# Token buffers moved onto the projected queries, and the first token load moved ahead of the last residual input

**Profiler page.** How to read it: one execution, slowest core, us unless ns; L and a number is a source line. 1 busy time by engine, 2 the same in 40 slices (tenths; PEclk the granted TensorE clock), 3 DMA queues, 4 the chain that set the end, 5 groups by cost and what they waited for, 6 DMA issues and landing times.

```text
span 1512.7 us, 28953 instructions; the slowest of 8 cores (1499.4 to 1512.7 us)
## 1 busy us (share of the span) xinstructions
PE 1427.1 (94%) x7226; PEld 658.2 (44%) x7226; DVE 1160.7 (77%) x2088; ACT 956.0 (63%) x1427; POOL 654.2 (43%) x1068
## 2 busy tenths in 40 slices
PE   6899999999999977779999999999999999999996
PEld 2444444444444533224444444444444444444444
DVE  1047766738877857889898898898899899898853
ACT  0125544426776537877777777777777777777642
POOL 7001112101112227876665665565656566545311
PEclk9899999999999889999999999999999999999998
DMA  9976888847777782010021021021031030010111
GB/s 130 162 201 208 240 264 252 269 135 236 241 269 256 258 225 84 1 36 1 29 63 57 29 74 47 29 78 43 29 80 41 29 92 29 29 57 29 56 70 43
DMA packets 83669, 170.29 MB, mean 113 GB/s; under 512 B 39040, under 2 KB 41376, under 8 KB 83504
## 3 DMA queue, kind: packets, MB, share of 16 engines
q1 hardware_dynamic: 67056, 128.57, 27.2%
q0 software_dynamic: 16448, 39.87, 11.1%
HBM read 132.72 MB, written 41.96 MB: 115 GB/s over the span
## 4 chain that ended last, share of the span: by engine, by line
PE 75%; DMA 7%; DVE 7%; issue 5%; ACT 3%; POOL 1%; DVEq 1%; SPq 0%; ACTq 0%; POOLq 0%
PE scores L672 27%; PE bank L613 25%; PE scores L476 6%; PE bank L452 5%; PE bank L501 5%; PE bank L440 4%; DMA STA<-w1t 3%; DMA STA<-w2t 2%; DVE F_y L925 2%; ACT F_g L1202 2%; DMA WqB<-wq 1%; DVE misc L816 1%; DMA s_xln<-XS 1%; DMA F_xq<-s_xq 1%; DVE V L724 1%
## 5 line engine op out<-in xcount | busy, mean ns | idle before, releaser
L613 PE MATMUL bank<-F_xq,W1q 128*128 128x512 bf16 (+1 forms) x2048 | 489.2, 383 | 26.5 <-DVE F_hs L916 18.9
L672 PE MATMUL scores<-W2q,F_g 128*128 128x512 fp8e4 x1984 | 463.8, 379 | 4.7 <-ACT F_g L1211 4.7
L1351 POOL TENSOR_TENSOR F_y<-F_y,F_z 128x512 f32<-128x512 f32 (+1 forms) x256 | 349.0, 1363 | 252.0 <-ACT F_z L1190 251.8
L613 PEld LDWEIGHTS bank<-F_xq,W1q 128*128 128x128 fp8e4 x2048 | 199.8, 99 | 281.6 <-issue 54.0
L672 PEld LDWEIGHTS scores<-W2q,F_g 128*128 128x128 bf16 x1984 | 193.7, 98 | 240.4 <-issue 8.1
L1182 ACT ACTIVATE F_y<-F_hs,cols 128x512 f32<-128x512 f32 x256 | 184.4, 720 | 157.0 <-DVE F_hs L916 140.3
L916 DVE TENSOR_TENSOR F_hs<-bank,F_m 128x512 f32<-128x512 f32 (+1 forms) x256 | 175.1, 684 | 67.4 <-PE bank L613 56.8
L1202 ACT ACTIVATE F_g<-F_y,cols 128x512 bf16<-128x512 f32 x256 | 183.9, 719 | 36.6 <-DVE F_y L925 35.3
L925 DVE SCALAR_TENSOR_TENSOR F_y<-F_hs,cols,F_y 128x512 f32<-128x512 f32 (+1 forms) x256 | 191.4, 747 | 1.8 <-POOL F_y L1351 1.6
L1000 DVE TENSOR_TENSOR F_u<-F_g,F_sbc 128x512 int8<-128x512 bf16 x256 | 190.5, 748 | 2.1 <-ACT F_sbc L1218 2.1
L1211 ACT CAST F_g<-F_u 128x512 bf16<-128x512 int8 x256 | 154.6, 605 | 47.1 <-DVE F_u L1000 46.8
(11 more groups left out here) (135 smaller groups left out, 1387.0 us busy)
## 6 DMA issues: line engine op xcount, KB each, us to landing
STA<-w1t SPq DMA_DIRECT2D x64, 512.0 KB, 6.9
STA<-w2t SPq DMA_DIRECT2D x48, 512.0 KB, 6.6
XS<-x SPq DMA_DIRECT2D x32, 512.0 KB, 4.2
s_xln<-XS POOLq DMA_DIRECT2D x32, 512.0 KB, 6.2
F_xt<-s_xln SPq DMA_DIRECT2D x32, 512.0 KB, 3.4
out<-F_xt SPq DMA_DIRECT2D x31, 512.0 KB, 2.6
XT<-xt POOLq DMA_DIRECT2D x32, 256.0 KB, 16.6
s_xq<-XQ POOLq DMA_DIRECT2D x32, 256.0 KB, 6.2
```

Of the source, the lines that this page charges most:

```text
L613: mm = pe.matmul(out=B[4 + (n + 2) % 3][:, 0:w], lhsT=W1q[:, e8, s * 128:(s + 1) * 128], rhs=F_xq[c % 2][:, e8, 512 - w:512], start=(e8 == ...
L672: mm = pe.matmul(out=B[2 * (j % 2) + h][:], lhsT=F_g[:, grow(c, cs), t * 128:(t + 1) * 128], rhs=W2q[:, cs, h * 512:(h + 1) * 512], start= ...
L1351: pool.tensor_tensor(out=y, in0=y, in1=F_z[n % 2][:, a:512], op=ALU.add).then_inc(tap0_done, 1)
```

**Timings so far.**

| what | value |
|---|---|
| median of 3 runs | 1511.26 us |
| the profiled execution's own time | 1514.22 us |
| span of its slowest core (core 4) | 1512.7 us |
| spans of the 8 cores | 1499.4 to 1512.7 us |
| PE busy | 1427.1 us, 94% of the span |
| DVE busy | 1160.7 us, 77% |
| ACT busy | 956.0 us, 63% |
| POOL busy | 654.2 us, 43% |

**Task.**

```python
q = X @ Wq.T + bq ; k = X @ Wk.T + bk ; v = X @ Wv.T + bv      # X: 16 x 2048 x 1024
scores = q @ k.T / sqrt(1024), masked where j > i
attn = softmax(scores, axis=-2)                                # over the queries
x = layernorm(X + attn @ v)
h = act_quant(x) @ weight_quant(w1).T                          # 1024 -> 4096, int8 and ternary
h = silu(depthwise_conv1d(h, conv_w, conv_b))                  # three taps along the tokens
y = act_quant(h) @ weight_quant(w2).T                          # 4096 -> 1024
out = layernorm(x + y)
```

**Change tried.** The token buffers `F_xq` go onto the projected queries' region (`RU`), and the convolution's buffers onto the value weights' (`RWV`). The load of token chunk 0 stands behind the weight tiles of the last row and ahead of that row's residual input; it waits for the scores of 28 rows, and chunk 1 for those of 32. GpSimd's first edge copy waits for the last value projection in place of the last scores. The token load itself, one transposing DMA of 512 tokens and one of the maxima, is as before.

```diff
-    foff = RU
+    foff = RWV
 ...
     F_hs = ...; F_y = ...; F_z0 = ...; F_Mx = ...
-    assert foff <= RG
+    assert foff <= RS
 ...
-    foff = RWV
+    foff = RU
     F_xq = [F_(f"F_xq{i}", [128, ECH, 512], BF16) for i in range(2)]
 ...
+        def load_tokens(c):
+            par = c % 2
+            w = 512 if c < NC - 1 else 511
+            t0 = 512 * c + 1
+            r0 = t0 + w - 512
+            if c < 2:
+                sp.wait_ge(s_mm, (NR - 4, NR)[c])
+            else:
+                sp.wait_ge(w1_mm, HCH * (c - 1))
+                sp.wait_ge(hs_done, HCH * (c - 1))
+            for p in range(2):
+                sp.wait_ge(xq_stored[p], 16 * min(2 * c + 3 - p, NT))
+            sp.wait_ge(m1_stored, 16 if c < 3 else 32)
+            sp.dma_start_transpose(out=F_xq[par][:], in_=s_xq[r0:r0 + 512, :]
+                                   ).then_inc(xq_in[par], 16)
+            sp.dma_start(out=F_m1[par][:, 0:w],
+                         in_=s_m1[t0:t0 + w].partition_broadcast(128)
+                         ).then_inc(m1_in[par], 16)
+
         for I in range(NR):
             for k in range(4):
                 load_weights(4 * I + k)
+            if I == NR - 1:
+                load_tokens(0)
             if I >= 2:
                 load_x(I)
 ...
-            if c == 0:
-                sp.wait_ge(v_mm, 2 * NR)
 ...
-        load_tokens(0)
         load_tokens(1)
 ...
-        pool.wait_ge(s_mm, NR)
+        pool.wait_ge(v_mm, 2 * NR)
         pool.wait_ge(h0_done, 1)
```

**Estimate beforehand.** The bound was TensorE's wait for the first tokens between attention and feed-forward. The slowest core gains about 6 us, core 3 becomes the floor near 1506, so 1511.3 - 5 gave a forecast of 1506.5 us, range 1503 to 1510.5.

**Effect.** About level: a run takes 0.34% more time than it did.

The kernel after takes 1516.57 us (median of 6 executions), beside 1510.73 us for the kernel before on the same chip, a ratio of 1.0034 with the interval 1.0021 to 1.0047. Beside the experiments, on another occasion, the same kernel again took 1.0026 (1.0012 to 1.0041) of the kernel before. One of these six ran at a lower clock (1610.65 us; the median of the other five is 1515.81); such cores and executions are left out of every ratio and of the medians and means that follow, but for one of the kernel before (1528.93 us) that the ratios of the first three experiments still count.

What follows compares the result with a forecast made beforehand.

Steps and rivals of the forecast that it cites:

- What bounds the seam: Between attention rows and feed-forward: TensorE idles 7.53 us for the first token block, held by SyncE's instruction order.
- Exchanging the regions is free: Token buffers on the projected queries' region: the load asks only for row 27's scores, long done; no cost counted.
- The floor of about 6 us from the last value product to ScalarE's first tap: Slowest core's seam: value products end at 552.84 us, ScalarE's first tap can start at about 558.9.
- The landing time of the moved load: Token load behind the last weight tile: issued about 539.4, lands near 550.3 after 10.9 us, ahead of TensorE's 552.84.
- The delay of the store and the input: Store releasing the last row's residual input, sharing DMA engines with the transpose: 1 to 2 us of delay allowed.
- The size of the gain: Whole kernel: slowest core gains about 6 us, core 3 about 2; the median falls by 5 us from 1511.3.
- The strongest way to the other side: At the seam, transpose crowds store and residual input; VectorE gets the last row about 11 us late: 1516 us, chance 0.07.

Runs made afterwards that it cites:

- the first three experiments: Against the kernel before: exchanged regions with the load in its old place, 0.999; the change with residual input in its own buffer, 0.9998; with a plain first copy, 0.9969.

**Why the prediction was wrong.**

The main cause of the slower time is that the transposing token load, moved ahead of the last residual input, runs among the last four weight tiles (2 MB) on the same queue: of the four, two were still in flight when it was issued on five cores, three on one and all four on two, the slowest among these, where before the change all had landed. There it becomes slow itself and slows the store beside it. It landed 16.3 us after its issue in place of 11.3, and the store on which the last residual input waits was released after 12.8 us in place of 5.7 (means of the 8 cores). The input that the store releases then set the end of the stretch: on every core, in both profiles of the changed kernel, ScalarE's first tap of the convolution, with which the common remainder of 948 us begins, came 4.9 us after that input had landed. With those four tiles cut to an eighth and the load still in the early place, the landing took 10.8 us and the release 7.9 us, and the kernel ran at 0.9968 of the time before (0.9951 to 0.9985) in place of 1.0026. So it is among the full tiles that the early load is slow; how much the smaller tiles, which leave a part of the weights unloaded, save by themselves no run shows.

Point by point:

- **What bounds the seam: right.** I held that TensorE's idle time behind the last value product is the wait for the first token block, bound by the order of SyncE's instructions. With a plain copy of the same bytes issued early, which leaves the tokens in the wrong order, that wait was gone on every core and the kernel took 0.9969 of the time before, with an interval (0.9923 to 1.0015) that reaches above 1; with the smaller weight tiles it was gone too, at 0.9968.
- **Exchanging the regions is free: right.** With the regions exchanged and the load in its old place the mean span of the cores was 1502.5 us, beside 1502.2 (uncertain by 0.9).
- **The floor of about 6 us from the last value product to ScalarE's first tap: right.** Where tokens and residual input were both in time, cores showed 6.3 us (four of the eight with the smaller weight tiles). What sets it is the last row's statistics and GpSimd's edge copy behind them.
- **The landing time of the moved load: wrong, and the first of the two steps that failed.** The load was to land 10.9 us after its issue and to be there ahead of TensorE. I carried over the 10.9 us landing and the 6.02 us hold of SyncE from the old place, where the weight tiles had landed before the load was issued. On the slowest core they became 21.5 and 13.4 us. So although the load was issued some 8 us earlier against the last value product, the tokens came only 2.8 us earlier on the mean (a wait of 3.5 us in place of 6.2).
- **The delay of the store and the input: wrong by size, and the step that set the time of the changed kernel.** For the store whose landing releases the last residual input I allowed 1 to 2 us of delay; it was 7.1 us (12.8 less 5.7). VectorE, which had never waited for that input, now waits 6.3 us on the mean and 10.55 us on the slowest core, and both its dequantisation of the first feed-forward group and the row statistics, behind which GpSimd's edge copy stands, follow that wait in program order. The edge copy came last and released the first tap on all eight cores. On seven of eight cores the input was issued when the store had landed, well after SyncE was free, so it was the contention and not the order in the queue that held it. On the eighth the two times fell together.
- **But curing that wait alone would not have saved the forecast.** With the input in a buffer of its own, waiting for no store and issued ahead of the tokens, VectorE's wait went altogether, while the transpose landed after 17.9 us, three cores waited over 11 us for it, and the mean span stayed 3.4 us above that of the kernel before.
- **The size of the gain had the two sizes held: not shown.** I had 5 us. With the four tiles cut to an eighth, which restores the landing and most of the release, the ratio is 0.32% below the kernel before, the medians 3.4 us (1511.1 beside 1514.5) and the mean spans 2.7 us, and part of that may be the smaller tiles' own. I took TensorE's idle time for what a core could gain. On cores 0, 3 and 5 of the kernel before, VectorE's first dequantisation waited for the maxima, which are loaded behind the tokens (4.9 us on core 3), so core 3, for which I had a gain of 2 us, stood 3.8 us above the floor of 6.3.
- **The strongest way to the other side** was named with its mechanism (the transpose crowds the store and the residual input) and with 1516 us, which is close to what happened (1516.57 us; VectorE waited 10.55 us for the input on the slowest core), and got a chance of 0.07. That the weight tiles are needed for it was not in it. The profile before held the warning: on its slowest core, from 536.0 to 552.9 us, the DMA engines were 73% busy at 223 GB/s, and from 549.2 to 555.2 us, while the transpose was issued with the residual input still landing, 96%. A load that filled them even there was not likely to keep its duration in a stretch three quarters full.

The Trainium skill, in "Advanced Engine Details and Errata", section "X-Bar Transpose (TRN2)", says that "TRN2 transpose DMAs are as fast as regular DMAs" and expects some 90% of a copy's bandwidth. Here that does not hold among the weight tiles: in the same place the plain megabyte landed in 8.9 us and the transposed one in 16.3, and with the tiles cut to an eighth the transposed one took 10.8. On two cores of the kernel before it took only 7.6 to 7.7. The measurement decides.

The Trainium skill's "DMA: Bandwidth & Descriptors", section "Queues, rings and completion order", has each DMA engine take turns between its queues, a packet at a time. The trace agrees as far as it goes: the delayed store belongs to GpSimd's queue and not to SyncE's, so it shared no queue with the transpose and was slowed all the same. No run here shows the turns themselves.

What stays open is where the transpose and the weight tiles meet, in the core's own DMA engines or in the memory that the cores share, since the smaller tiles lightened both on all cores at once. The number of full tiles in flight does not put the cores in order either: with two of them on core 5 the load landed after 17.5 us, with four on core 7 after 15.5. Open too is why the same load lands after 7.6 us on one core and after 14.3 on another in the kernel before.

**What to carry to other kernels.**

A DMA's duration belongs to the place where it was measured. Before moving one, look at what is in flight in the new place, at the busy share of the DMA engines there, and at which other transfers' landings release something. A transposing load in particular is best put where little else is moving: here it took 16 us among weight tiles and 11 without them, and the transfers that it delayed mattered as much as the load itself.

**What the runs showed of the hardware that was not expected.**

- The transposing load of 1 MB held the issuing SyncE for 5.8 to 6.4 us (means over the cores) where the weight tiles ahead of it had landed or were cut to 256 KB, for 9.2 to 9.6 us right behind 2 MB of them, and for 13.0 us with the residual input (0.5 MB) between as well (up to 16.8 us on one core). A plain copy of the same bytes held it for 0.4 us.
- While the load was being issued on the slowest core, about 2600 packets under 512 B took 13.5 us with the DMA engines counted as busy nearly all along; a busy share near full did not mean a high rate (162 GB/s there, and 223 GB/s at a share of 0.73 in the kernel before).
- The distance from ScalarE's first tap to the end, over 60% of the kernel, was the same within 1.2 us (947.3 to 948.5) on every core of all eight profiles. The differences between the cores' spans all arise before it.
